# Two-layer perceiver block: projection products and maxima of the first cross attention interleaved in runs of nine and six

**Profile.** The page is one execution under the profiler, slowest core; times in us unless marked ns, Lnnn a source line. Parts: engine busy times, 40 slices in busy tenths (PEclk is TensorE's granted clock), DMA queues, the critical chain, the costliest instruction groups (busy, mean ns, idle before and its releaser), DMA issues. The chain is left out here.

```text
span 1826.2 us, 24651 instructions
## 1 busy us (share of the span) xinstructions
PE 1592.0 (87%) x8437; PEld 894.2 (49%) x8440; DVE 1308.3 (72%) x3459; ACT 1140.1 (62%) x2150; POOL 321.7 (18%) x299
## 2 busy tenths in 40 slices
PE   6799999999996999999999999677543578789797
PEld 5466666666663444444444444264411444553686
DVE  3577877778776688888878888769868575577542
ACT  3466666666664989889999898543181316367331
POOL 3422423224221000000000000046034311230000
PEclk9899999999997899999999999888866878889999
DMA  5434333343333655454445544250200460270320
GB/s 162 138 139 139 130 111 129 139 139 129 111 107 103 154 125 123 113 119 116 116 116 122 125 117 106 71 175 1 93 1 0 121 146 2 76 168 2 115 93 23
DMA packets 103600, 192.32 MB, mean 105 GB/s; under 512 B 9012, under 2 KB 13140, under 8 KB 102964
## 3 DMA queue, kind: packets, MB, share of 16 engines
q1 hardware_dynamic: 103476, 190.75, 36.6%
HBM read 123.38 MB, written 51.42 MB: 96 GB/s over the span
## 5 line engine op out<-in xcount | busy, mean ns | idle before, releaser
L526 ACT ACTIVATE mix_probs<-l0x_bank 128x512 f32<-128x512 f32 x1024 | 515.2, 632 | 55.3 <-PE l0x_bank L590 54.2
L370 DVE CUSTOM_DVE_ANT_0 cm_above<-l0x_bank,cm_above 128x256 f32<-128x256 f32 x1024 | 372.8, 421 | 127.3 <-ACT cm_above L317 126.8
L557 DVE TENSOR_TENSOR mix_halves<-mix_probs 128x1024 f32<-128x1024 f32 x256 | 307.9, 1223 | 120.5 <-ACT mix_probs L526 106.8
L317 ACT ACTIVATE cm_above<-l0x_bank 128x512 f32<-128x512 f32 x512 | 280.1, 601 | 126.6 <-PE l0x_bank L402 126.1
L590 PE MATMUL l0x_bank<-l0x_qs,mix_ks 98*128 98x512 f32 x1024 | 287.9, 417 | 8.8 <-DMA l0x_qs<-mix_nm 8.6
L590 PEld LDWEIGHTS l0x_bank<-l0x_qs,mix_ks 98*128 98x128 f32 x1024 | 181.0, 190 | 184.8 <-ACT mix_probs L526 126.3
L609 PE MATMUL l0x_bank<-mix_probs,mix_v 128*32 128x512 f32 x2048 | 254.6, 600 | 0.9 <-issue 0.9
L41 PE MATMUL l0x_bank<-cm_wv,cm_ctx 128*128 128x512 f32 x768 | 214.4, 415 | 0.0
L41 PE MATMUL l0x_bank<-cm_ctx,cm_wk 128*128 128x512 f32 x768 | 210.5, 411 | 1.4 <-DVE prep_q_lo L271 1.4
L563 DVE TENSOR_TENSOR mix_psums<-mix_halves 128x512 f32<-128x512 f32 x256 | 169.9, 684 | 0.0
L41 PEld LDWEIGHTS l0x_bank<-cm_wv,cm_ctx 128*128 128x128 f32 x768 | 135.5, 189 | 55.1 <-issue 31.5
(11 more groups left out here) (350 smaller groups left out, 1868.2 us busy)
## 6 DMA issues: line engine op xcount, KB each, us to landing
mix_ks<-ctx_keys SPq DMA_DIRECT2D x192, 256.0 KB, 4.5
ctx_keys<-cm_k_cut SPq DMA_DIRECT2D x32, 1024.0 KB, 4.3
cm_ctx_raw<-ctxT SPq DMA_DIRECT2D x32, 512.0 KB, 6.4
ctx_values<-cm_v SPq DMA_DIRECT2D x16, 1024.0 KB, 5.4
mix_v<-ctx_values SPq DMA_DIRECT2D x64, 256.0 KB, 2.6
w_raw<-L_ffn_w SPq DMA_DIRECT2D x2, 4096.0 KB, 14.4
gu_raw<-L_ffn_w_gate SPq DMA_DIRECT2D x3, 1024.0 KB, 5.3
gu_raw<-L_ffn_w_up SPq DMA_DIRECT2D x3, 1024.0 KB, 5.2
```

The source lines that it names most:

```text
L317: nc.scalar.activation(above[n % MX_SLOTS][:], bank[:, b:b + 2, HALF:], ACT.Relu).then_inc(max_cut, 1)
L370: nc.vector.tensor_tensor_reduce(out=rest, in0=bank[:, b + j, 0:HALF], in1=rest, scale=1.0, scalar=-FAR, op0=ALU.add, op1=ALU.max, accum_o ...
L526: nc.scalar.activation(probs[n % NPROBS][:, j, t, :], bank[:, i % RING, :], ACT.Exp, scale=SCALE).then_inc(ring_read, 1)
L557: nc.vector.tensor_tensor(halves[i % 2][:], p[:, j, 0:2, :], p[:, j, 2:4, :], ALU.add).then_inc(halved, 1)
```

**Timings so far.**

| | before |
|---|---|
| median of 3 runs | 1834.22 us (1833.93 to 1836.87) |
| profiled execution, own time | 1828.0 us |
| its span in the trace | 1826.2 us |
| TensorE busy (matmul) | 1592.0 us, 87% of the span |
| VectorE busy | 1308.3 us, 72% |
| ScalarE busy | 1140.1 us, 62% |
| GpSimd busy | 321.7 us, 18% |
| mean granted TensorE clock | 0.922 |

**Computes.**

```python
def _L0_xattn_ref(query, key, value, W_q, W_k, W_v, W_o):
    q, k, v = proj(query, W_q), proj(key, W_k), proj(value, W_v)   # (B, 16, S, 32)
    scores = jnp.einsum('bhqd,bhkd->bhqk', q, k) * scale
    p_attn = jax.nn.softmax(scores, axis=-1)
    x = jnp.einsum('bhqk,bhkd->bhqd', p_attn, v)
    return x.transpose(0, 2, 1, 3).reshape(B, S, D_MODEL) @ W_o.T

x = x + _L0_xattn_ref(_layernorm(x), ctx_1024, ctx_1024, L0_xattn_W_q, ...)   # query 512 x 512, context 8192 x 512
...                                                                # five more sublayers, not touched
```

**Patch.** The chunk is now counted in 32 steps of three products. Every three steps (nine products, across the bounds of the tiles) three pairs of heads follow, one for each slot. The pairs lie half a chunk behind the keys as before, and at the last step all that are left follow. ScalarE and VectorE walk the same steps, so copies and subtractions stand between the pairs where TensorE's order puts them. The products, pairs, buffers and semaphores are the same.

```diff
+STEPS = 2 * KT * KT
+BEHIND = STEPS // 2
+TOTAL_STEPS = STEPS * CHUNKS
+SLOTS_TOTAL = PAIRS * CHUNKS
+
+def pairs_begun(s):
+    if s + 1 == TOTAL_STEPS:
+        return SLOTS_TOTAL
+    return MX_SLOTS * (max(0, s + 1 - BEHIND) // MX_SLOTS)
+
+def pairs_after(s):
+    return range(pairs_begun(s - 1), pairs_begun(s))
+
+def pair_place(n):
+    return n // PAIRS, n // (2 * KT) % (HEADS // HPG), n // 2 % KT, n % 2
...
         @block.scalar
+            for s in range(TOTAL_STEPS):
+                c, m = s // STEPS, s // KT % KT
+                if s % KT == KT - 1 and s % STEPS < BEHIND:
+                    act.wait_ge(k_full, KT * c + m + 1)
...
+                    nc.scalar.copy(k_cut[c % 2][0][:, m, 0:CHUNK], bank[:, 6 + m % 2, :]).then_inc(k_hi_n, 1)
...
+                elif s % KT == KT - 1:
+                    act.wait_ge(v_full, KT * c + m + 1)
...
+                    nc.scalar.copy(v[c % 2][:, :, m, :], bank[:, 6 + m % 2, :].rearrange("p (g d) -> p g d", g=KT)).then_inc(v_n, 1)
+                for n in pairs_after(s):
+                    b = 2 * (n % MX_SLOTS)
+                    act.wait_ge(max_full, n + 1)
+                    nc.scalar.activation(above[n % MX_SLOTS][:], bank[:, b:b + 2, HALF:], ACT.Relu).then_inc(max_cut, 1)
...
         @block.vector
+            for s in range(TOTAL_STEPS):
+                c, m = s // STEPS, s // KT % KT
+                if s % KT == KT - 1 and s % STEPS < BEHIND:
...
+                    nc.vector.tensor_tensor(k_cut[c % 2][1][:, m, :], bank[:, 6 + m % 2, :], f32(k_cut[c % 2][0][:, m, 0:CHUNK]),
+                                            ALU.subtract).then_inc(k_lo_n, 1)
+                for n in pairs_after(s):
+                    cn, g, t, h = pair_place(n)
...
         @block.tensor
-                        for half in range(2):
-                            k0 = HALF_TILES * half
-                            ins = split_product(nc.tensor, bank[:, 6 + m % 2, :], lambda k: wk[0][:, k0 + k, cols], lambda k: wk[1][:, k0 + k, cols],
-                                                lambda k: b[0][:, k0 + k, :], lambda k: b[1][:, k0 + k, :],
-                                                steps=HALF_TILES, start=half == 0, stop=half == 1)
-                            if half == 1:
-                                ins.then_inc(k_full, 1)
-                            for quad in before[2 * m + half:2 * m + half + 1]:
-                                maxima(*quad)
...
+            for s in range(TOTAL_STEPS):
+                c, m, k = s // STEPS, s // KT % KT, s % KT
+                b, cols = ctx[c % 2], slice(P * m, P * m + P)
+                if s % STEPS < BEHIND:
...
+                    ins = split_product(nc.tensor, bank[:, 6 + m % 2, :], lambda _: wk[0][:, k, cols], lambda _: wk[1][:, k, cols],
+                                        lambda _: b[0][:, k, :], lambda _: b[1][:, k, :], steps=1, start=k == 0, stop=k == KT - 1)
+                    if k == KT - 1:
+                        ins.then_inc(k_full, 1)
...
+                for n in pairs_after(s):
+                    cn, g, t, h = pair_place(n)
+                    slot = 2 * (n % MX_SLOTS)
+                    if h == 0:
+                        pe.wait_ge(k_diff, KT * cn + g + 1)
                     if n >= MX_SLOTS:
                         pe.wait_ge(max_read, 2 * (n - MX_SLOTS + 1))
                     for j in (2 * h, 2 * h + 1):
                         part = slice(DH * j, DH * j + DH)
+                        ins = nc.tensor.matmul(bank[:, slot + j % 2, :], q_hi[part, g, P * t:P * t + P], k_cut[cn % 2][0][part, g, HALF:],
                                                start=True, stop=True)
                     ins.then_inc(max_full, 1)
```

More of the change, by code:

```diff
@@ L310, in _ @@
         def _(act):
[L311 to L338, removed]
-                        act.wait_ge(v_stored[c % 2], 16 * (c // 2))
-                    nc.scalar.copy(v[c % 2][:, :, t, :], bank[:, 6 + t % 2, :].rearrange("p (g d) -> p g d", g=KT)).then_inc(v_n, 1)
-                    excess(own[2 * t + 1:2 * t + 2])
@@ new lines, in _ @@
+            for s in range(TOTAL_STEPS):
+                c, m = s // STEPS, s // KT % KT
+                if s % KT == KT - 1 and s % STEPS < BEHIND:
+                    act.wait_ge(k_full, KT * c + m + 1)
+                    if c >= 2 and m == 0:
+                        act.wait_ge(k_stored[c % 2], 32 * (c // 2))
+                        act.wait_ge(max_read, 2 * PAIRS * (c - 1))
+                    nc.scalar.copy(k_cut[c % 2][0][:, m, 0:CHUNK], bank[:, 6 + m % 2, :]).then_inc(k_hi_n, 1)
+                    if c == 0 and m == KT - 1:
+                        after(act, prepared)
+                elif s % KT == KT - 1:
+                    act.wait_ge(v_full, KT * c + m + 1)
+                    if c >= 2 and m == 0:
+                        act.wait_ge(v_stored[c % 2], 16 * (c // 2))
+                    nc.scalar.copy(v[c % 2][:, :, m, :], bank[:, 6 + m % 2, :].rearrange("p (g d) -> p g d", g=KT)).then_inc(v_n, 1)
[3 more added lines that the diff above has]
+                    nc.scalar.activation(above[n % MX_SLOTS][:], bank[:, b:b + 2, HALF:], ACT.Relu).then_inc(max_cut, 1)
@@ L362, in _ @@
         def _(dve):
-            def maxima(c, g, t):
-                for h in range(2):
-                    n = 2 * quad_number(c, g, t) + h
+            for s in range(TOTAL_STEPS):
+                c, m = s // STEPS, s // KT % KT
+                if s % KT == KT - 1 and s % STEPS < BEHIND:
+                    if c == 1 and m == 0:
+                        after(dve, prepared)
+                    dve.wait_ge(k_hi_n, KT * c + m + 1)
+                    if c >= 2 and m == 0:
+                        dve.wait_ge(k_stored[c % 2], 32 * (c // 2))
+                    nc.vector.tensor_tensor(k_cut[c % 2][1][:, m, :], bank[:, 6 + m % 2, :], f32(k_cut[c % 2][0][:, m, 0:CHUNK]),
+                                            ALU.subtract).then_inc(k_lo_n, 1)
+                for n in pairs_after(s):
+                    cn, g, t, h = pair_place(n)
                     b = 2 * (n % MX_SLOTS)
@@ L371, in maxima @@
                                                        scale=1.0, scalar=-FAR, op0=ALU.add, op1=ALU.max,
[L372 to L377, removed]
-                        maxima(*quad)
[L379 to L388, removed]
+                                                       accum_out=mxc[:, t, head, cn:cn + 1]).then_inc(max_read, 1)
@@ L390, in _ @@
         @block.tensor
         def _(pe):
[L392 to L404, removed]
@@ L406, in _ @@
             pe.wait_ge(wk_lo, KT)
             pe.wait_ge(q_lo_n, KT)
[L408 to L412, removed]
+            for s in range(TOTAL_STEPS):
+                c, m, k = s // STEPS, s // KT % KT, s % KT
+                b, cols = ctx[c % 2], slice(P * m, P * m + P)
+                if s % STEPS < BEHIND:
+                    if k == 0:
                         if m == 0:
@@ L419, in _ @@
                             pe.wait_ge(v_n, KT * (c - 1) + m + 3)
-                        cols = slice(P * m, P * m + P)
-                        for half in range(2):
-                            k0 = HALF_TILES * half
-                            ins = split_product(nc.tensor, bank[:, 6 + m % 2, :], lambda k: wk[0][:, k0 + k, cols], lambda k: wk[1][:, k0 + k, cols],
-                                                lambda k: b[0][:, k0 + k, :], lambda k: b[1][:, k0 + k, :],
-                                                steps=HALF_TILES, start=half == 0, stop=half == 1)
-                            if half == 1:
-                                ins.then_inc(k_full, 1)
-                            for quad in before[2 * m + half:2 * m + half + 1]:
[L429 to L451, removed]
+                    ins = split_product(nc.tensor, bank[:, 6 + m % 2, :], lambda _: wk[0][:, k, cols], lambda _: wk[1][:, k, cols],
+                                        lambda _: b[0][:, k, :], lambda _: b[1][:, k, :], steps=1, start=k == 0, stop=k == KT - 1)
@@ new lines, in _ @@
+                    if k == KT - 1:
+                        ins.then_inc(k_full, 1)
+                else:
+                    if k == 0:
+                        if c == 0 and m == 0:
+                            pe.wait_ge(wv_lo, KT)
+                        if m < 2:
+                            pe.wait_ge(k_lo_n, KT * c + m + 3)
+                        else:
+                            pe.wait_ge(v_n, KT * c + m - 1)
+                    ins = split_product(nc.tensor, bank[:, 6 + m % 2, :], lambda _: b[0][:, k, cols], lambda _: b[1][:, k, cols],
+                                        lambda _: wv[0][:, k, :], lambda _: wv[1][:, k, :], steps=1, start=k == 0, stop=k == KT - 1)
+                    if k == KT - 1:
+                        ins.then_inc(v_full, 1)
@@ new lines, in _ @@
+                for n in pairs_after(s):
[3 more added lines that the diff above has]
```

(8 more changed lines are left out.)

**Effect.** About level: a run takes 0.3% more time than it did.

The kernel became slower: 1838.68 us (median of 14 runs, 1835.98 to 1843.08) against 1833.44 us (14 runs, 1829.09 to 1837.71). The ratio is 1.003, with a 95% interval of 1.0019 to 1.0041.

A forecast was written before the change was run, and what follows sets the result against it. TensorE's products were taken as the bound; fewer switches less serial maxima and slot waits gave 32.4 us a chunk against 32.6, some 3 us, plus perhaps 2 from the start and a cheaper third pair: 1829 us, range 1812 to 1843.

The forecast's parts named there:

- TensorE's saving: Product and maxima cycles: nine products and three pairs, unhindered, take 2.89 us, 30.8 us a chunk against 32.6.
- the new waits: Third slot, all three filled at once: waits and copies lengthen the cycle from 2.89 to about 3.04 us, 32.4 a chunk.
- That TensorE sets the pace before the change: Between 250 and 300 us TensorE is busy 50.00 of 50 us, VectorE 39.34, ScalarE 32.51; 32.6 us a chunk.
- That a product takes 0.21 us and the two switches 0.58 us of the cycle: Old 2.04 us cycle: six products 1.25 us, four maxima about 0.21, the remaining 0.58 the 128-row/32-row switches.
- That the third pair runs behind the first and takes 0.21 us: New cycle's maxima: the third pair shares the first's row groups, so runs serially, about 1.1 us a chunk back.
- That the third slot is free 3.4 us after the group's start and wanted after 3.15, and that half of the difference stays: Third pair's slot in the new cycle: about half of 0.25 us remains as waiting, making the cycle 3.02 us.
- That copies delay one cycle in four, 0.02 us a cycle: Copies in the new cycles: they delay one cycle in four, raising the cycle from 3.02 to about 3.04 us.
- That the start gives a little: Start, nine instead of six products before the first key wait: with a cheaper third pair, may give 2 us more.
- Chances that gave faster more than twice the weight of slower: Whole kernel's time: chances 0.53 faster, 0.23 within 0.2%, 0.24 slower.

**Why the prediction was wrong.**

The kernel became 0.3% slower because filling all three slots at once (the pairs of banks that hold the maxima's products until VectorE has read them) makes every second group of three pairs wait for its last slot, and these waits cost more than the switches between 128-row and 32-row products saved. With VectorE's reductions cut to half their columns (the maxima of half of the keys are left out), so that no slot is waited for, the changed kernel needs 31.08 us for a chunk of 512 context rows and the kernel before 32.43; as they are, they need 33.13 and 32.63. TensorE's work fell by 1.35 us a chunk, its waits for slots rose from 0.20 to 2.05 us, and the 0.50 us left over makes the phase 7.4 us longer in the two profiled executions, and the kernel 5.2 us slower in the medians.

The prediction named these two effects and their signs, but forecast 0.2 us a chunk in favour of the change, 1829 us in all. Two terms of its sum were mis-sized, and both errors went the same way: it put TensorE's saving at 1.8 us a chunk, where 1.35 was measured, and the new waits at 1.6, where 1.85 was measured. Point by point, with a cycle as one run of products and the group of pairs behind it:

- That TensorE sets the pace before the change: right in the main. Shorter reductions or halved ReLUs took 0.20 us from its chunk of 32.63 us. But the prediction counted all of the 32.6 us as TensorE's work, which puts its saving 0.20 us too high.
- That a product takes 0.21 us and the two switches 0.58 us of the cycle: this step failed. The 0.21 us came from six weight loads taken as evenly spaced; the second starts 0.11 us after the first, the others 0.23 to 0.24 us apart. A product costs 0.233 us, by long runs in a later stage (48 from one start to the next in 11.20 us) and by the difference of cycles with three and six products. A group's first pairs with both switches then cost 0.63 us, where the prediction had 0.58 + 0.21 = 0.79. In the new cycle the two errors nearly cancel, which was luck: it was put at 2.89 us without waits, 30.8 us a chunk, and takes 2.917 us, 31.08. That is another 0.25 us of saving that was not there. The Trainium skill says under "Key Properties" of TensorEngine Tiling (Array Packing) that changing the tiling mode drains TensorE; the trace agrees, with 0.35 us in which no weights are loaded ahead of each group of 32-row products.
- That the third pair runs behind the first and takes 0.21 us: right, 0.19 us measured; the second pair is free.
- That the third slot is free 3.4 us after the group's start and wanted after 3.15, and that half of the difference stays: the mechanism was right. Cycles without a wait, 2.93 us, alternate with cycles of mostly 3.22 to 3.26 us. The size was too small. In the group that was read the slot was used 3.44 us after the group's start (0.12 us after VectorE's last read, where 0.06 had been taken) and would have been used at about 3.13, so the wait is 0.31 and not 0.25 us.
- That copies delay one cycle in four, 0.02 us a cycle: about right. With copies and subtractions behind the pairs the chunk fell by 0.29 us, 0.027 us a cycle. All waits together were put at 0.15 us a cycle, 1.6 us a chunk; they are 0.19 us and 2.05 us, of which the kernel before had 0.20.
- That the start gives a little: right. The first chunk took 41.0 us and not 41.9.

So the sum was a small difference of two larger terms, 1.8 us saved and 1.6 us lost a chunk. Errors of 0.45 and 0.25 us in them turned its sign. Rounding alone was as large as the forecast gain: the prediction's savings and costs add up to 32.6 - 3.1 + 1.1 = 30.6 us a chunk, its new cycle to 30.8. Chances that gave faster more than twice the weight of slower were not earned by terms known to a few hundredths of a microsecond a cycle.

That the wait is the cause, and can be had out, is shown by a kernel with the new run lengths in which every ReLU is made in two halves, one for each head, and copies and subtractions stand behind the pairs: 31.70 us a chunk, 1822.02 us, 0.9932 of the kernel before (0.992 to 0.9944). The halved ReLUs alone in the kernel before gave 1832.49 us, no difference that can be told. The Trainium skill warns under "PSUM Bottleneck" of the same page that after tiling has sped TensorE up, the evacuation of PSUM may become the limit; the trace agrees for the last slot only, in that the six reductions that follow every 0.35 us decide when it is free; on the average VectorE is busy for 77% of the time.

**What to carry to other kernels.**

Grouping work to save switches also makes it arrive in bursts, and the last buffer of a burst is free only when the consumer has drained the whole burst: add up the consumer's chain from the burst's start, not its average load (VectorE was at 77% here). Then shorten the head of that chain, here by handing over each head's half of a ReLU as it is done, and move work that nobody waits for behind it. When a forecast is the difference of two terms of equal size, price each from a long steady run rather than from the first instructions of a short one.

**What the runs showed that had not been expected.**

**One subtraction's place.** With the old run lengths, VectorE's 0.69 us subtraction ahead of a quad's reductions instead of behind them made the chunk 32.99 us and not 32.62, and the kernel took 1842.98 us against 1833.26. The chunks account for 5.6 of these 9.7 us; in the two profiled executions the phase ends 4.5 us later and the code behind it takes 4.6 us more, for which the subtraction is not shown to be the cause. VectorE still stood 0.4 us ahead of the next quad's reductions; what counted was that the subtraction stood ahead of a read that frees a slot.

**The clock of later stages.** The code behind the phase is the same in all kernels, and yet it took from 1244.1 us (before) to 1256.7 us (the walk by steps with one pair behind every three products) in the profiled executions; in the changed kernel it took 1246.9 us. One place of it, 48 products after TensorE had stood for 10.5 us and transposed for 3.65 us, in the kernel before, and then in the changed kernel with the copies behind and the first ReLU halved:

```profile
1215.43 11.23 PE L41 MATMUL dc_ps_b<-dc_xt,dw_w 128*128 128x512 f32 x48 [1.49 <-DVE dc_xt L1026]
```

```profile
1209.43 14.10 PE L41 MATMUL dc_ps_b<-dc_xt,dw_w 128*128 128x512 f32 x48 [1.49 <-DVE dc_xt L1011]
```

The windows of those two stretches (columns as above) show the granted clock, 1.00 against 0.73, a mean between the levels of 1.2 and 2.4 GHz:

```profile
1215.00:1226.60 11.60, 11.17 (x49) 8.94 (x49) 9.19 (x8) 9.23 (x12) 6.41 (x4) 1.00 0.01 1
```

```profile
1209.00:1221.00 12.00, 11.57 (x38) 9.28 (x39) 8.66 (x8) 9.21 (x12) 6.36 (x4) 0.73 0.01 1
```

So in one run the clock was at its upper level for all of these products, and in the other it rose only during them, at the same work: 11.23 against 14.10 us. Such differences make single spans differ by several microseconds more or less than the phase does, and this is why the chunk was used to compare kernels here. What decides it in a given run was not tried.
